# One decoder step on one core: own buffers for the sorted batches at the end, and a new order

**Trace summary.** One profiled execution on the slowest core, in us unless ns is written; L12 is line 12 of the kernel. 1 busy time (PEld: TensorE's weight loads), 2 busy tenths in 40 slices (PEclk: granted clock), 3 DMA queues, 4 the chain that ended last, 5 costly groups with the idle time before them and its releaser, 6 DMA issues.

```text
span 634.5 us, 13558 instructions
## 1 busy us (share of the span) xinstructions
PE 613.2 (97%) x4804; PEld 573.7 (90%) x4804; DVE 490.0 (77%) x1202; ACT 374.5 (59%) x734; POOL 233.6 (37%) x233
## 2 busy tenths in 40 slices
PE   6799899999999999999999999999999999999998
PEld 4689889999999989999999999989999989889895
DVE  4895799397978787977888888889699983674573
ACT  3896477357745675558645784567367654673332
POOL 6963540045234332424162334250423400314661
DMA  7340000001000001001010100100001234443342
GB/s 265 105 137 1 17 20 1 3 18 39 2 35 18 23 18 35 18 2 39 2 51 2 26 23 26 40 17 1 36 6 35 92 97 130 150 139 103 109 137 97
DMA packets 30593, 33.55 MB, mean 53 GB/s; under 512 B 5208, under 2 KB 26880, under 8 KB 30528
## 3 DMA queue, kind: packets, MB, share of 16 engines
q1 hardware_dynamic: 26880, 25.41, 12.7%
q0 software_dynamic: 2304, 6.29, 3.0%
q10 hardware_dynamic: 1344, 0.99, 0.5%
HBM read 20.46 MB, written 12.06 MB: 51 GB/s over the span
## 4 chain that ended last, share of the span: by engine, by line
PE 84%; DVE 9%; POOL 3%; issue 2%; DMA 1%; ACT 1%; DVEq 0%; ACTq 0%; POOLq 0%; SPq 0%
PE bank_C L788 3%; PE bank_F L788 3%; PE bank_G L788 2%; PE bank_Y L811 2%; PE bank_Y L812 2%; PE bank_Y L813 2%; PE bank_A L788 2%; PE bank_E L788 2%; DVE mx L1467 2%; PE bank_D L919 2%; PE bank_B L788 2%; PE bank_G L919 2%; PE bank_D L788 2%; PE bank_G L703 1%; DVE t L1458 1%
## 5 line engine op out<-in xcount | busy, mean ns | idle before, releaser
L1290 POOL TENSOR_TENSOR rot_c<-rot_c,rot_s 128x512 f32<-128x512 f32 x40 | 51.7, 1296 | 93.2 <-DVE rot_s L1450 92.6
L1340 POOL TENSOR_TENSOR ri<-ss,half_neg 128x8 f32<-128x8 f32 x16 | 26.2, 1646 | 31.6 <-DVE ss L1531 31.1
L811 PE MATMUL bank_Y<-w_hi,att_hi 128*128 128x256 f32 x128 | 37.4, 292 | 0.0
L812 PE MATMUL bank_Y<-w_lo,att_hi 128*128 128x256 f32 x128 | 36.2, 283 | 0.0
L813 PE MATMUL bank_Y<-w_hi,att_lo 128*128 128x256 f32 x128 | 36.1, 282 | 0.0
L1360 POOL DMA_INDIRECT prob<-ys,row_at x24 | 23.1, 962 | 27.2 <-DMA ys<-rot_s 17.6
L1357 POOL DMA_INDIRECT xs<-arena,row_at x12 | 11.9, 993 | 44.9 <-DVE row_at L1686 42.1
L788 PE MATMUL bank_C<-val,prob 128*128 128x65 f32 x208 | 25.0, 273 | 0.0
L788 PEld LDWEIGHTS bank_C<-val,prob 128*128 128x128 f32 x208 | 24.3, 192 | 0.3 <-ACT prob L1126 0.3
L811 PEld LDWEIGHTS bank_Y<-w_hi,att_hi 128*128 128x128 f32 x128 | 24.2, 189 | 0.1
L812 PEld LDWEIGHTS bank_Y<-w_lo,att_hi 128*128 128x128 f32 x128 | 24.2, 189 | 0.1
(11 more groups left out here) (869 smaller groups left out, 2466.5 us busy)
## 6 DMA issues: line engine op xcount, KB each, us to landing
...
```

What stands on the lines that cost most here:

```text
L811: mm(o, l_hi, r_hi, start=(g == 0 and it == 0 and p == 0), stop=False, skip_group_check=True)
L812: mm(o, l_hi, r_lo, start=False, stop=False, skip_group_check=True)
L1290: tt(rot[n % 2], rot[n % 2], rot_s[n % 2][:].rearrange("p t h d -> p (t h) d"), ALU.add).then_inc(done["a_rot"], 1)
L1340: tt(ri[n][:], ss[n][:], half_neg[:], ALU.pow).then_inc(done["b_ri"], 1)
```

**Old kernel.**

| what | before |
|---|---|
| time, median of 3 runs (range) | 637.83 us (637.21 to 638.17) |
| the profiled execution: its own time, its span | 636.33 us, 634.5 us |
| granted TensorE clock | 1.0 |
| PE, DVE, ACT, POOL busy | 97%, 77%, 59%, 37% of the span |
| PE busy between 0 and 10, 20 and 30, 520 and 540 us | 4.86 of 10, 6.70 of 10, 18.63 of 20 us |
| PE busy between 620 and 630 us | 9.16 of 10 us |
| idle products of PE starting at 599.37, 601.23, 606.71, 622.29, 624.15 us | 2, 5, 1, 2, 1 of them; one row of five took 1.25 us |
| waits of PE starting behind those at 601.23 and 624.15 us | 0.33 and 0.84 us |

**Reference program.**

```python
x = _layernorm(x + _L0_attn_ref(x, Wq, Wkv, Wo, bo))
x = _layernorm(x + _L0_xattn_ref(ctx_768, x, mask, ...))
x = _layernorm(x + _L0_ffn_ref(x, gate_w, expert_w))
# _L0_ffn_ref:
w, sel = top_k(xf @ gate_w.T, 2)
w = softmax(w)
expert_out = einsum('nc,edc->ned', xf, expert_w)
out = einsum('ne,ned->nd', w_full, expert_out)
```

**Modification.** Each of the six sorted batches gets a buffer for its gathered results (`yg`) and one for its x2 (`kept`), in tiles whose last use by batch 7's self attention is over; `s_y` writes to two result tiles of its own in place of over x2. The semaphores of `s_took` and `s_back` are one per batch. The 30 idle products of batch 7 are gone, and the 14 of batch 0 stand in one row at the front. The fills of constants are two steps, the constants `same` and `columns` are loaded by SyncE behind `a_ldn` and no longer by ScalarE, and the lists of all five engines are ordered anew (of the lists only the parts that bear on this are shown).

```diff
--- before.py
+++ after.py
@@ -36,7 +36,7 @@
-PAIRED = dict(c_scat=64, c_keep=16, s_get=32, s_put=16, s_took=64, s_back=16, s_out=16)
+PAIRED = dict(c_scat=64, c_keep=16, s_get=32, s_put=16, s_out=16)
...
     "PE": """
-        0.idle:0 0.idle:1 0.idle:2 0.idle:3 0.idle:4 0.idle:5 0.a_proj:K/A 0.idle:6 0.idle:7 0.idle:8 0.idle:9
-        0.idle:10 0.idle:11 0.idle:12 0.idle:13 0.a_proj:V/B 0.b_ct/C 0.a_proj:0/D 0.a_turn:K/E 0.a_proj:1/F
...
-        7.b_pv:0/D 6.c_expert:3/C 7.b_scores:1:0/F 7.b_scores:1:1/B 7.b_scores:1:2/A 0.s_sum/E 7.b_pv:1/G 1.s_sum/D
-        7.b_ot/C 6.c_expert:4/F 6.c_expert:5/B 7.b_wo/A 6.c_expert:6/G 7.idle:0 7.idle:1 6.c_expert:7/E 7.idle:2
-        7.idle:3 7.idle:4 7.idle:5 7.idle:6 7.c_x2t/C 2.s_sum/F 7.c_gate/B 7.idle:7 7.c_expert:0/A 3.s_sum/D
-        7.c_expert:1/G 7.c_expert:2/E 7.c_expert:3/C 7.c_expert:4/B 7.c_expert:5/A 7.c_expert:6/F 4.s_sum/G 7.idle:8
-        7.idle:9 7.c_expert:7/E 7.idle:10 5.s_sum/C 7.idle:11 7.idle:12 7.idle:13 7.idle:14 7.idle:15 7.idle:16
-        7.idle:17 7.idle:18 7.idle:19 7.idle:20 7.idle:21 7.idle:22 7.idle:23 7.idle:24 7.idle:25 7.idle:26 7.idle:27
-        7.idle:28 7.idle:29
+        0.idle:0 0.idle:1 0.idle:2 0.idle:3 0.idle:4 0.idle:5 0.idle:6 0.idle:7 0.idle:8 0.idle:9 0.idle:10 0.idle:11
+        0.idle:12 0.idle:13 0.a_proj:K/A 0.b_ct/B 0.a_turn:K/C 0.a_proj:V/D 0.a_proj:0/E 0.a_proj:1/F 0.a_proj:2/G
...
+        7.b_scores:0:0/B 7.b_scores:0:1/G 7.b_scores:0:2/E 6.c_expert:4/C 7.b_pv:0/A 6.c_expert:5/D 7.b_scores:1:0/F
+        7.b_scores:1:1/B 7.b_scores:1:2/G 0.s_sum/E 7.b_pv:1/C 6.c_expert:6/A 7.b_ot/D 6.c_expert:7/F 1.s_sum/B
+        7.b_wo/G 2.s_sum/C 3.s_sum/A 7.c_x2t/D 4.s_sum/F 7.c_gate/E 7.c_expert:0/G 7.c_expert:1/B 5.s_sum/D
+        7.c_expert:2/E 7.c_expert:3/C 7.c_expert:4/A 7.c_expert:5/G 7.c_expert:6/B 7.c_expert:7/E
...
     "POOL": """
-        0.fills 0.a_xlo 0.b_crs 0.a_rot:K 0.a_bias 0.b_clo 0.a_rot:0 0.a_rot:1 0.w_plo:4 0.a_rot:2 0.a_rot:3 1.a_xlo
...
-        7.b_clo 7.b_cri 6.b_rrs 7.b_zlo 7.b_bias 7.b_ri:q 7.b_ri:k 0.s_took 1.s_took 2.s_took 0.s_rs 3.s_took 1.s_rs
-        7.b_rrs 6.c_rs 4.s_took 2.s_rs 5.s_took 3.s_rs 4.s_rs 7.c_rs 5.s_rs
+        0.fills:0 0.fills:1 0.a_xlo 0.b_crs 0.a_rot:K 0.a_bias 0.b_clo 0.a_rot:0 0.w_plo:4 0.a_rot:1 0.a_rot:2
...
+        7.b_clo 7.b_cri 6.b_rrs 7.b_zlo 7.b_bias 7.b_ri:q 7.b_ri:k 0.s_took 1.s_took 2.s_took 3.s_took 0.s_rs 4.s_took
+        1.s_rs 7.b_rrs 5.s_took 2.s_rs 6.c_rs 3.s_rs 4.s_rs 5.s_rs 7.c_rs
...
     "SP": """
-        0.w_load:0 0.w_load:1 0.b_ldc 0.w_load:2 0.w_load:3 0.a_ldn 0.s_consts 0.w_load:4 1.a_ldx 0.w_load:5
...
-        0.s_pad:1 0.s_pad:2 0.s_pad:3 0.s_pad:4 0.s_pad:5 0.s_pad:6 0.s_pad:7 0.s_get:0 0.s_get:1 0.s_get:2 0.s_get:3
-        0.s_put:0 0.s_put:1 0.s_get:4 0.s_get:5 0.s_put:2 0.s_put:3 0.s_get:6 0.s_get:7 0.s_put:4 1.s_back 0.s_put:5
-        0.s_get:8 0.s_get:9 0.s_put:6 0.s_get:10 0.s_put:7 0.s_get:11 0.s_put:8 0.s_get:12 0.s_put:9 0.s_get:13
-        0.s_put:10 0.s_get:14 0.s_put:11 0.s_get:15 0.s_put:12 0.s_put:13 0.s_put:14 0.s_put:15 0.s_out 2.s_back
-        1.s_out 3.s_back 6.c_out 2.s_out 4.s_back 3.s_out 5.s_back 4.s_out 7.c_out 5.s_out
+        0.w_load:0 0.b_ldc 0.w_load:1 0.w_load:2 0.w_load:3 0.a_ldn 0.gains 0.s_consts 0.w_load:4 1.a_ldx 1.b_ldc
...
+        0.s_pad:1 0.s_pad:2 0.s_pad:3 0.s_pad:4 0.s_pad:5 0.s_pad:6 0.s_pad:7 0.s_back 1.s_back 2.s_back 0.s_get:0
+        0.s_get:1 3.s_back 4.s_back 0.s_get:2 0.s_get:3 0.s_put:0 0.s_get:4 0.s_put:1 0.s_put:2 0.s_get:5 0.s_get:6
+        0.s_put:3 0.s_put:4 0.s_get:7 0.s_get:8 0.s_put:5 5.s_back 0.s_put:6 0.s_get:9 0.s_get:10 0.s_put:7 0.s_get:11
+        0.s_put:8 0.s_get:12 0.s_put:9 0.s_get:13 0.s_put:10 0.s_get:14 0.s_put:11 0.s_get:15 0.s_put:12 0.s_put:13
+        0.s_put:14 0.s_put:15 0.s_out 1.s_out 2.s_out 6.c_out 3.s_out 4.s_out 5.s_out 7.c_out
...
         done = {name: sem(f"{name}_done") for name in sorted({step[0] for step in steps.count})
-                if name not in ("w_load", "a_row", "idle", *PAIRED)}
+                if name not in ("w_load", "a_row", "idle", "s_took", "s_back", *PAIRED)}
         landed = {name: [sem(f"{name}_landed{n}") for n in range(2)] for name in PAIRED}
+        took_in, back_in = ([sem(f"{name}_in{n}") for n in range(NS)] for name in ("s_took", "s_back"))
         w_in = [sem(f"w_in{n}") for n in range(SLOTS)]
         c_in, g_in = sem("c_in"), sem("g_in")
         row_in = [sem(f"row_in{n}") for n in range(2)]
...
         xg = [k1[0][:, 2 * i:2 * i + 2, :].bitcast(F32).rearrange("p a n -> p (a n)") for i in range(2)]
         xs_hi, xs_lo = [k2[0][:, 0:2, :], x_hi[:]], [k2[0][:, 2:4, :], x_lo[:]]
         yb = [t[:].rearrange("p t h d -> p (t h d)") for t in rot_s]
-        yg = [t[:].rearrange("p j n -> p (j n)") for t in prob]
-        kept = [x_t, x_n]
+
+        yg = [t[:].rearrange("p h n -> p (h n)").bitcast(F32) for t in (*t1, *t2)]
+        yg += [t[:].rearrange("p j n -> p (j n)") for t in prob]
+        kept = [t[1][:, 2 * i:2 * i + 2, :].bitcast(F32) for t in (k1, k2) for i in range(2)] + [x_t[:], x_n[:]]
+        result = [t[:].rearrange("p t h d -> p t (h d)") for t in (att, rot_s[0])]
         def weights(t, name, chunk, c0, c1):
             at = W_AT[name] + chunk * W_WIDTH[name]
...
         def sums_of(b):
             return [bank[steps.bank["s_sum", b]][:, it * D:(it + 1) * D] for it in range(NT)]
+        def result_of(b):
+            return [result[b % 2][:, it, :] for it in range(NT)]
+
         def kept_of(b):
-            return [kept[b % 2][:].rearrange("p a n -> p (a n)")[:, it * D:(it + 1) * D] for it in range(NT)]
+            return [kept[b].rearrange("p a n -> p (a n)")[:, it * D:(it + 1) * D] for it in range(NT)]
         def landed_ge(engine, name, n):
...
             def s_consts(b):
                 sp.dma_start(xr[:, 0, 0:P], ins["tri"]).then_inc(done["s_consts"], 16)
+
+            def gains(b):
+                sp.dma_start(same[:], ins["same"].partition_broadcast(P)).then_inc(g_in, 16)
+                sp.dma_start(columns[:], ins["columns"]).then_inc(g_in, 16)
             def c_keep(b):
                 sp.wait_ge(done["b_x2"], nth("b_x2", b))
...
                              yb[i % 2].rearrange("p (j c) -> p j c", j=2)).then_inc(landed["s_put"][i % 2], 16)
             def s_back(b):
-                if b < 2:
-                    last = [("a_xlo", B - 1), ("a_norm", B - 1)][b]
-                    sp.wait_ge(done[last[0]], nth(*last))
-                    if b:
-                        sp.wait_ge(done["b_z"], nth("b_z", B - 1))
+                if b < 4:
+                    sp.wait_ge(done["a_scores"], nth("a_scores", B - 1, HKV - 1, 1, NT - 1))
+                elif b == 4:
+                    sp.wait_ge(done["a_xlo"], nth("a_xlo", B - 1))
                 else:
-                    landed_ge(sp, "s_out", b - 2)
+                    sp.wait_ge(done["a_norm"], nth("a_norm", B - 1))
+                    sp.wait_ge(done["b_z"], nth("b_z", B - 1))
                 landed_ge(sp, "c_keep", b)
                 sp.nop(nofuse=True)
-                sp.dma_start(kept[b % 2][:], x2_kept[b].rearrange("(t p) c -> p t c", p=P)).then_inc(landed["s_back"][b % 2], 16)
+                sp.dma_start(kept[b], x2_kept[b].rearrange("(t p) c -> p t c", p=P)).then_inc(back_in[b], 16)
             def s_out(b):
                 sp.wait_ge(done["s_y"], nth("s_y", b))
                 sp.nop(nofuse=True)
-                sp.dma_start(out[b].rearrange("(t p) c -> p t c", p=P), kept[b % 2][:]).then_inc(landed["s_out"][b % 2], 16)
+                sp.dma_start(out[b].rearrange("(t p) c -> p t c", p=P), result[b % 2]).then_inc(landed["s_out"][b % 2], 16)
             def a_ldx(b):
                 sp.wait_ge(done["a_xlo"], nth("a_xlo", b - 1))
...
                 sp.nop(nofuse=True)
                 sp.dma_start(out[b].rearrange("(t p) c -> p t c", p=P), x2[b % 2][:]).then_inc(done["c_out"], 16)
...
             def s_sum(b):
-                landed_ge(pe, "s_back", b)
-                landed_ge(pe, "s_took", b)
+                pe.wait_ge(back_in[b], 16)
+                pe.wait_ge(took_in[b], 2 * NT * 16)
                 pe.wait_ge(done["s_diag"], nth("s_diag", b))
                 o = take(("s_sum", b))
                 for it in range(NT):
                     dst = o[:, it * D:(it + 1) * D]
                     for n in range(2):
                         at = (n * NT + it) * D
-                        mm(dst, diagonal(b, n * NT + it), yg[b % 2][:, at:at + D], start=(n == 0), stop=False)
+                        mm(dst, diagonal(b, n * NT + it), yg[b][:, at:at + D], start=(n == 0), stop=False)
                     ins_ = mm(dst, ident[:], kept_of(b)[it], start=False, stop=True)
                 ins_.then_inc(done["s_sum"], 1)
...
             def consts(b):
                 nc.scalar.dma_start(by_row[:], ins["by_row"]).then_inc(c_in, 16)
-            def gains(b):
```

(114 more changed lines are left out.)

354 lines of the change are left out of this document (138 added, 216 removed).

**After the run.** Change in run time: +0.4%.

The change made the kernel slower: 638.96 us (median of 20 runs) against 636.6 us (median of 20 runs of the kernel before, the three above among them), a ratio of 1.004 with a 95% interval of 1.0025 to 1.0055. The prediction was 633.8 us. (The table ahead of the prediction gives 637.83 us, the median of the first three of these runs.)

The account below looks back on a forecast made before the run. TensorE, busy for nearly the whole span, was taken to bound the kernel. From 637.8 us, 2.8 at the end and 1.5 at the start gave 633.5, middle zero; 633.8 us was taken, range 629.8 to 638.0.

Parts of the forecast that it names:

- 2.8 us won at the end: At the end, batch 5's store and load waits go, batch 7's finish takes about 0.7 us longer: about 2.8 us gained.
- 1.5 us won at the start: At the start, all 14 idle products stand before the K projection, 8 of them formerly behind it: 1.5 us gained.
- nothing in the middle: The middle, reordered throughout, was taken as zero, uncertain by 2 us either way.
- the 24 gathers would not take it all back: At the end, 24 gathers need 30 us; POOL done near 610.5, last data about 3 us later, ahead of TensorE's end.
- The strongest way to a slower kernel: Batch 7's reciprocal root on POOL starts about 3 us later, middle loses 2 us, start wins nothing: 640 us; slower 0.14.
- 19 idle products at the very end are worth nothing: At the end, the last 19 idle products cover time in which other work ends anyway, so are worth nothing.

**Why the prediction was wrong.**

Forecast were 633.8 us against 637.8 us, from 2.8 us won at the end, 1.5 us won at the start and nothing in the middle (the sum of these is 633.5). Measured was 0.4% more time, 638.96 against 636.6 us. The main cause is the new order of the first 60 us, on all engines: with the old beginning put back the changed kernel took 629.35 us (0.9906 of the kernel before), and the new beginning alone made the kernel before take 647.14 us (1.0175). It costs 8.5 to 11 us and outweighs what the rest of the change wins, about 6 us. More than half of the 8.5 us is TensorE's clock: with 37 idle products put into its waits the changed kernel took 633.98 us, about 4.8 us less.

**The step that failed is the start: "1.5 us" won.** The reasoning looked at TensorE up to the K projection. That part came true: with all 14 idle products ahead of it, its products ran at 0.12 us each in place of 0.21, which is the 2.4 in place of the 1.2 GHz level. But 8 of these idle products had stood behind K, from 10.6 to 13.4 us, and kept TensorE busy until VectorE had split the weights of the next projection, V. With them moved forward the gap stayed open, a wait of 3.3 us, and V began at 14.36 in place of 13.47 us, at the low level. The prediction counted the 2.65 us that they took and not what they covered. VectorE it named only as a limit on the gain and not as a source of new waits. The full lists of the two kernels show these: the transpose of K, which needs POOL and VectorE, stands ahead of V and projection 0 and no longer behind them, and two weight splits of VectorE stand ahead of row maxima that TensorE waits for. In the trace of the changed kernel TensorE waited 3.3 us for that transpose, and 2.1 and 2.9 us for row maxima; the splits stand ahead of the last. In that execution V's weights were split only by 14.03 us, so the place of the transpose cost V at most 0.3 us. In an execution of the kernel with weight splits moved later on VectorE and ScalarE they were split by 12.85 us, and the transpose held V up until 15.99.

**The forecast had no term for the clock.** Behind the wait of 3.3 us the products ran at the lower level up to 16.7 us, and behind those at 23.5 and 26.4 us (1.1 and 2.1 us) it was at the lower level again from 30.35 us. It rose for a short time from 33.7 us on, and was low again behind the wait of 2.9 us, to 50.9 us. From 38 to 51 us 52 products were done in place of 89. With 37 idle products in the waits and every useful step in its place the time fell to 633.98 us, so the clock was about 4.8 us of the loss, more than half of the 8.5 us by the medians. It shows in every run: the mean granted clock was 0.993 to 0.998 with these products and 0.977 to 0.988 without. The Trainium skill, "TensorE: Matmul & The Clock Gate", section "HAM oscillation — how this bites in real kernels", describes this pattern, waits for inputs that throw the clock back so that the next products start cold. The trace agrees with the pattern: the granted clock of 0.51 from 38 to 51 us stands behind 2.1 and 2.9 us of waiting. The waits in the section's example are about 3 to 5 us, and here shorter ones were followed by a fall; for this kernel the measurement decides.

The rest of the loss, about 3.7 us, is put down to the waits and what stands behind them; this is argued and not parted by a run. It does not sit in one step. With VectorE's two splits moved alone the time was 639.91 us, since ScalarE's gate weights, ahead of its exponentials, waited for them (2.5 us in place of 2.9). With the splits and these gate weights moved behind the exponentials on both engines it was 635.08 us (0.9973, 0.9939 to 1.0008), 1.9 to 6.7 us less than the change as it was. This overlaps with the clock's share: in the traced execution the first products with the probabilities ran at full clock. Not tried by themselves were the place of the transpose of K, the 8 idle products back behind K, and SyncE's new order of loads, with which ScalarE began the second part of the weights at 10.00 in place of 6.55 us.

**The middle was taken as zero, uncertain by 2 us.** By the run with new buffers and end alone (633.99 us, 0.9972) against the run with the old start alone put back (0.9906) the new order between 60 and 500 us wins about 4 us (1.8 to 6.6). In the traces TensorE was busy 2.4 us more there, and the first gather began 4.55 us earlier. About 1.7 us of that may be clock at the start of one of the two executions, an estimate, but over all runs the mean granted clocks of the two kernels lie in the same range.

**The end was right in direction and near in size.** Forecast were 2.8 us; new buffers, no idle products and the new end alone gave 0.28%, about 1.8 us (0.4 to 3.2), and in the traces 3.3 us from the first gather to the end (54.1 against 57.4 us). The reason given held too: the last sorted batch no longer waits for a store and a load in turn. That the 24 gathers would not take it all back held: forecast was that POOL is done with them 33.4 us behind the start of the first, measured 32.8 us. Here the Trainium skill bears on how a row is read: "Perfetto Trace Analysis", section "DMA Instruction — SWDGE (GPSIMD)", says that the profiler's end for such an instruction is the last descriptor written and not the data moved. The trace agrees: the rows show 0.95 us each, and the median from issue to landing was 2.9 us before.

**The strongest way to a slower kernel named in the prediction was not the one that came.** It was batch 7's root queued behind the fifth group of gathers, 3 us later. That happened, 27.1 us behind the first gather against 24.1, and the chain that ended last runs through it. But it did not undo the gain of the end. Its other halves missed: the middle was to lose 2 us and won about 4, and that the new order "wins nothing at the start" was far too mild. The range of 629.8 to 638.0 us held no case in which the start loses 8 us.

The claim that 19 idle products at the very end are worth nothing was not tested alone; their removal is within the 1.8 us.
